# Attention probabilities transposed in two 64-row halves with one copy, and VectorE's and GpSimd's side work placed anew

**Profile.** How to read it: one execution, slowest core, us unless ns; L and a number is a source line. 1 busy time by engine, 2 the same in 40 slices (tenths; PEclk the granted TensorE clock), 3 DMA queues, 4 the chain that set the end, 5 groups by cost and what they waited for, 6 DMA issues and landing times. The chain is left out here.

```text
span 4853.8 us, 106163 instructions
## 1 busy us (share of the span) xinstructions
PE 4657.3 (96%) x41612; PEld 3253.9 (67%) x41612; DVE 3661.4 (75%) x6947; ACT 2853.7 (59%) x5313; POOL 1985.1 (41%) x2463
## 2 busy tenths in 40 slices
PE   7999999999999999989999889999999998989999
PEld 5666766667777677766666656666666666656666
DVE  7988888986666666679998777877787757846555
ACT  6888988889999899878888811111111113122111
POOL 1111111117777777731010067777777771200000
PEclk9999999999999999999999989999999999999999
DMA  3211221111121112111111042121221220132553
GB/s 100 65 56 61 63 60 53 52 48 55 54 55 55 46 52 57 53 53 48 55 46 48 29 108 60 56 56 56 56 59 54 56 50 29 36 117 104 204 199 148
DMA packets 220176, 329.26 MB, mean 68 GB/s; under 512 B 84256, under 2 KB 149024, under 8 KB 216480
## 3 DMA queue, kind: packets, MB, share of 16 engines
q1 hardware_dynamic: 168000, 295.04, 18.5%
q0 software_dynamic: 49152, 26.63, 3.4%
q10 hardware_dynamic: 2528, 0.79, 0.1%
HBM read 201.80 MB, written 103.74 MB: 63 GB/s over the span
## 5 line engine op out<-in xcount | busy, mean ns | idle before, releaser
L491 DVE CUSTOM_DVE_ANT_0 sc<-ps,mb 128x1024 f32<-128x1024 f32 x1024 | 1245.9, 1221 | 485.6 <-PE ps L765 282.6
L402 ACT ACTIVATE pT<-ps 128x512 f32<-128x512 f32 x2048 | 1112.3, 598 | 237.0 <-PE ps L774 233.5
L971 ACT ACTIVATE x_hid<-x_ps,x_b 128x512 f32<-128x512 f32 x512 | 350.9, 687 | 1477.8 <-PE x_ps L962 1477.7
L394 ACT ACTIVATE sc<-sc,top 128x1024 f32<-128x1024 f32 x1024 | 1182.9, 1155 | 48.3 <-DVE top L491 44.2
L774 PEld LDWEIGHTS ps<-ident,sc 128*128 128x128 f32 x8192 | 896.1, 141 | 454.1 <-issue 436.3
L774 PE MATMUL ps<-ident,sc 128*128 128x128 f32 x8192 | 1108.2, 278 | 0.5 <-ACT pT L402 0.5
L1124 POOL DMA_INDIRECT m_G<-tab_scratch,m_arena x768 | 905.7, 1179 | 263.1 <-issue 226.0
L962 PE MATMUL x_ps<-x_xT,x_w 128*128 128x512 f32 x2048 | 925.4, 599 | 18.7 <-PEq L1486 10.5
L980 PE MATMUL x_ps<-x_w,x_hid 128*128 128x256 f32 x4096 | 937.2, 381 | 0.0
L980 PEld LDWEIGHTS x_ps<-x_w,x_hid 128*128 128x128 f32 x4096 | 765.9, 190 | 151.0 <-issue 59.6
L315 POOL DMA_INDIRECT cells_scratch<-skey,sidx x624 | 618.9, 992 | 216.0 <-issue 216.0
(11 more groups left out here) (235 smaller groups left out, 4522.8 us busy)
## 6 DMA issues: line engine op xcount, KB each, us to landing
adjb<-in_adj SPq DMA_DIRECT2D x128, 512.0 KB
early_scratch<-x_y SPq DMA_DIRECT2D x92, 512.0 KB
l_early<-early_scratch SPq DMA_DIRECT2D x23, 2048.0 KB, 8.4
xb<-in_x SPq DMA_DIRECT2D x128, 128.0 KB, 3.9
qd<-qf SPq DMA_DIRECT2D x128, 128.0 KB
x_scratch<-xb SPq DMA_DIRECT2D x128, 128.0 KB
xnT_scratch<-xn2T SPq DMA_DIRECT2D x32, 512.0 KB, 4.6
x_xT<-xnT_scratch SPq DMA_DIRECT2D x32, 512.0 KB, 5.3
```

The costliest lines, as they stand in the source:

```text
L394: act.activation(sc[:, u % SCR, :], sc[:, u % SCR, :], ACT.Exp, bias=top[:, u % 16:u % 16 + 1], scale=-1.0, accum_out=den[:, u % 16:u % 16 ...
L402: act.activation(pT[:, u % PTR, half * 512:half * 512 + 512], ps[:, T0 + half, :], ACT.Copy).then_inc(s_pc, 1)
L491: dve.tensor_tensor_reduce(out=sc[:, u % SCR, :], in0=ps[:, at:at + 2, :].rearrange("p b n -> p (b n)"), in1=mb[:, T % 4, :], scale=1.0, s ...
L971: act.activation(self.hid[:, n % 2, f, :], self.ps[:, f % 2, :], ACT.Gelu, bias=self.b1[:, n % NE, f:f + 1]).then_inc(self.s_act, 1)
```

**Starting point.**

| | before |
|---|---|
| median of 3 runs | 4857.08 us (4853.83 to 4857.93) |
| profiled execution, span | 4855.54 us, 4853.8 us |
| TensorE matmul busy | 4657.3 us (96%) |
| weight loads busy | 3253.9 us (67%) |
| VectorE busy | 3661.4 us (75%) |
| ScalarE busy | 2853.7 us (59%) |
| GpSimd busy | 1985.1 us (41%) |
| transposes of the probabilities | 8192 matmuls, 1108.2 us busy |
| copies of the transposed | 2048, 1112.3 us busy, 598 ns each |

**Computes.**

```python
# x: (16, 1024, 256) f32, adj: (16, 1024, 1024) int32, 8 heads of 32
x = x + attention(layernorm(x), adj)       # softmax over the neighbours that adj allows, f32
x = x + ffn(layernorm(x), edge_index)
# ffn: scores from attention over 1048576 edges (gather, softmax by target, sum), layernorm, mean over heads,
#      top 2 of 4 experts by score, out = sum of gate * (gelu(x @ W1 + b1) @ W2 + b2)
```

**Patch.** A unit's probabilities are transposed by sixteen matmuls, two at a time: rows 0 to 63 into the first bank and rows 64 to 127 into the second. One copy takes both banks and puts the halves side by side. VectorE's norms, mask and edge work move to other units of the tile, mostly behind the odd ones; the four steps on the table's coefficients are spread over two tiles, and the buckets begin 16 units into their stage and not 8. Masks are made by GpSimd except in the "cells" stage. The scatter issues 13 transfers in each tile and no longer one or two groups of eight.

```diff
+        def masked_by_pool(j):
+            return j >= 2 and EDGE_WORK[(j - 2) // TN] != "cells"
...
+            def make_mask(j):                         # GpSimd
+                pool.wait_ge(s_adj[j % 2], times(j, 2))
+                if j >= 4:
+                    pool.wait_ge(s_mx, H * (j - 3))
+                pool.tensor_scalar(mb[:, j % 4, :], adjb[:, j % 2, :], 0, -MASKED, ALU.is_equal, ALU.mult).then_inc(s_mask[1], 1)
...
+                if T + 2 < TILES and masked_by_pool(T + 2):
+                    make_mask(T + 2)
...
-                    for k in range(GROUPS * (T - first) // slots_of, GROUPS * (T - first + 1) // slots_of):
-                        scatter(k)
+                    for m in range(ROW_CAP * (T - first) // slots_of, ROW_CAP * (T - first + 1) // slots_of):
+                        scatter(m)
...
-                for half in range(2):
-                    act.wait_ge(s_pt, 2 * u + half + 1)
-                    act.activation(pT[:, u % PTR, half * 512:half * 512 + 512], ps[:, T0 + half, :], ACT.Copy).then_inc(s_pc, 1)
+                act.wait_ge(s_pt, 2 * u + 2)
+                act.activation(pT[:, u % PTR, :].rearrange("p (c r n) -> p r c n", c=TN, r=2), ps[:, T0:T0 + 2, :].rearrange("p r (c n) -> p r c n", c=TN),
+                               ACT.Copy).then_inc(s_pc, 1)
...
+            COEFFICIENTS = (7, 9, 11, 15)
...
+            BUCKET_LAG = 2 * H
+            SHARES = (1, 1, 0, 2, 1, 0, 1, 2)
...
+                u, end = u // H * H + sum(SHARES[:u % H]), u // H * H + sum(SHARES[:u % H + 1])
...
-                    if k == 2:
+                    if k == 3:
                         if 0 <= T - 3 < TILES:
                             second_norm(T - 3)
                         if 0 <= T - 2 < TILES:
                             second_measure(T - 2)
-                    if k == 4:
+                    if k == 5:
                         if T + LN_LEAD < TILES:
                             first_norm(T + LN_LEAD)
                         if T + LN_LEAD + 1 < TILES:
                             first_measure(T + LN_LEAD + 1)
-                    if k == 6 and T + 2 < TILES:
+                    if k == 7 and T + 2 < TILES and not masked_by_pool(T + 2):
                         make_mask(T + 2)
...
+                    for step, at in enumerate(COEFFICIENTS):
+                        R = T - 4 - at // H
+                        if k == at % H and 0 <= R < TILES and R % TN == TN - 1:
+                            coefficients(R // TN, step)
...
                 pe.wait_ge(s_exp, u + 1)
+                if u:
+                    pe.wait_ge(s_pc, u)
                 for c in range(TN):
-                    if u and c % 4 == 0:
-                        pe.wait_ge(s_pc, 2 * u - 1 + c // 4)
-                    last = pe.transpose(ps[:, T0 + c // 4, (c % 4) * P:(c % 4 + 1) * P], sc[:, u % SCR, c * P:(c + 1) * P], ident[:, :])
-                    if c % 4 == 3:
-                        last.then_inc(s_pt, 1)
+                    for r in range(2):
+                        rows = slice(64 * r, 64 * r + 64)
+                        last = pe.transpose(ps[:, T0 + r, 64 * c:64 * c + 64], sc[rows, u % SCR, c * P:(c + 1) * P], ident[rows, rows])
+                        if c == TN - 1:
+                            last.then_inc(s_pt, 1)
```

More of the change, by code:

```diff
@@ L143, in attention_phase @@
         s_tabo = [sem(f"s_tabo{n}") for n in range(2)]
-        s_xn, s_preT, s_xnT, s_v, s_vt, s_kq, s_kqc, s_xbo, s_mask = (
-            sem("s_" + n) for n in ("xn", "preT", "xnT", "v", "vt", "kq", "kqc", "xbo", "mask"))
+        s_xn, s_preT, s_xnT, s_v, s_vt, s_kq, s_kqc, s_xbo = (
+            sem("s_" + n) for n in ("xn", "preT", "xnT", "v", "vt", "kq", "kqc", "xbo"))
+        s_mask = [sem("s_mask0"), sem("s_mask1")]
         s_sc, s_mx, s_exp, s_pt, s_pc, s_pv, s_oc = (sem("s_" + n) for n in ("sc", "mx", "exp", "pt", "pc", "pv", "oc"))
@@ L178, in bank_of_projection, with masked @@
             return T0 + n % 2 if n < KQ_LEAD else B7
+        def masked_by_pool(j):
+            return j >= 2 and EDGE_WORK[(j - 2) // TN] != "cells"
+        def masked(j):
+            mine = masked_by_pool(j)
+            return s_mask[mine], sum(masked_by_pool(n) == mine for n in range(j + 1))
         def of_kq(n):
@@ L198, in load_adj @@
                 if j >= 2:
-                    sp.wait_ge(s_mask, j - 1)
+                    sp.wait_ge(*masked(j - 2))
                 sp.dma_start(adjb[:, j % 2, :], d.adj[b, t * P:(t + 1) * P, :]).then_inc(s_adj[j % 2], 16)
@@ L248, in _ @@
             load_segment(1)
-            for T in range(TILES + 6):
+            for T in range(TILES + 7):
                 at = T - EDGE_WORK.index("buckets") * TN
@@ L271, in _ @@
                     sp.dma_start(d.xnT[half // 2, :, :, half % 2 * 512:half % 2 * 512 + 512], xn2T[:, half % 2, :, :]).then_inc(s_xnTo[half % 2], 16)
-                j = T - 5
+                j = T - 6
                 if 0 <= j < TILES and j % TN == TN - 1:
@@ L302, in add_bo, with stage_keys @@
                 pool.tensor_tensor(xb[:, j % (2 * TN), :], xb[:, j % (2 * TN), :], bo[:, :], ALU.add).then_inc(s_xbo, 1)
-            def scatter(k):
+            def make_mask(j):
[3 more added lines that the diff above has]
+                pool.tensor_scalar(mb[:, j % 4, :], adjb[:, j % 2, :], 0, -MASKED, ALU.is_equal, ALU.mult).then_inc(s_mask[1], 1)
+            def stage_keys(k):
                 b = k % 2
@@ L313, in scatter @@
                 pool.tensor_tensor(dummy[:, 1:2], dummy[:, 0:1], dummy[:, 0:1], ALU.add).then_inc(s_stage, 1)
-                for c in range(WORD):
-                    pool.indirect_dma_start(d.cells, bass.IndirectOffsetOnAxis(ap=sidx[:, b, c:c + 1], axis=0), skey[:, b, c:c + 1], None,
-                                            bounds_check=P * CELLS - 1, oob_is_err=False).then_inc(s_scat[b], 16)
+            def scatter(m):
+                b, c = m // WORD % 2, m % WORD
+                if c == 0:
+                    stage_keys(m // WORD)
+                pool.indirect_dma_start(d.cells, bass.IndirectOffsetOnAxis(ap=sidx[:, b, c:c + 1], axis=0), skey[:, b, c:c + 1], None,
+                                        bounds_check=P * CELLS - 1, oob_is_err=False).then_inc(s_scat[b], 16)
             setup(1, pool.memset(ident[:, :], 0.0))
@@ L472, in make_mask @@
                 dve.wait_ge(s_adj[j % 2], times(j, 2))
-                dve.tensor_scalar(mb[:, j % 4, :], adjb[:, j % 2, :], 0, -MASKED, ALU.is_equal, ALU.mult).then_inc(s_mask, 1)
+                dve.tensor_scalar(mb[:, j % 4, :], adjb[:, j % 2, :], 0, -MASKED, ALU.is_equal, ALU.mult).then_inc(s_mask[0], 1)
             def take_values(j):
@@ L484, in mask_and_maximum @@
                 if u % H == 0:
-                    dve.wait_ge(s_mask, T + 1)
+                    dve.wait_ge(*masked(T))
                 if u % 2 == 0:
@@ L529, in take_table, with coefficients @@
                 dve.tensor_copy(tab[:, b % 2, t, 0:GC], ps[:, B6, 2 * P:2 * P + GC]).then_inc(s_tab, 1)
[L530 to L536, removed]
+            COEFFICIENTS = (7, 9, 11, 15)
+            def coefficients(b, step):
+                mine, n = tab[:, b % 2, :, :], step // 2
+                if step == 0:
+                    dve.wait_ge(s_tab, TN * (b + 1))
+                if step % 2 == 0:
+                    link(dve.tensor_tensor(tmp16[:, :, :], mine[:, :, 0:GC], att[:, n, None, :].to_broadcast([P, TN, GC]), ALU.mult))
+                else:
+                    link(dve.tensor_reduce(mine[:, :, GC + 4 * n:GC + 4 * n + 4], tmp16[:, :, :].rearrange("p t (h e) -> p t h e", h=4),
+                                           AX_X, ALU.add))
+                if step == 3:
                     dve.sem_inc(s_tabs, 1)
@@ L640, in bucket_step @@
                         dve.sem_inc(s_bucket, 1)
+            BUCKET_LAG = 2 * H
+            SHARES = (1, 1, 0, 2, 1, 0, 1, 2)
             def edges_within(b, u):
                 work = EDGE_WORK[b]
+                u, end = u // H * H + sum(SHARES[:u % H]), u // H * H + sum(SHARES[:u % H + 1])
                 if work == "segments":
-                    first, end = SEGMENTS[b]
+                    first, last = SEGMENTS[b]
                     each = 7 + SEG_CAP // 4
-                    for m in range((end - first) * each * u // 64, (end - first) * each * (u + 1) // 64):
+                    for m in range((last - first) * each * u // 64, (last - first) * each * end // 64):
                         segment_step(first + m // each, m % each)
@@ L650, in edges_within @@
                     each = 2 * len(ROWS) + 17
-                    for m in range(each * u // 64, each * (u + 1) // 64):
+                    for m in range(each * u // 64, each * end // 64):
                         if m < 2 * len(ROWS):
@@ L656, in edges_within @@
                 elif work == "buckets":
-                    each, turns = 2 + BSEG_CAP // 4, 64 * EDGE_WORK.count("buckets") - H
```

(9 more changed lines are left out.)

**Estimate beforehand.** The prediction took TensorE to bound the kernel while scatters run, with small waits for VectorE elsewhere. Its terms, +74 +20 -70, gave some +24 us and a forecast of 4,878 us, range 4,700 to 4,940.

**Outcome.** Run time went down by 2.2%.

The changed kernel takes 4746.38 us (4745.03 to 4746.96), against 4856.61 us before: a ratio of 0.9775 (0.9763 to 0.9787), 110 us faster. The time lies inside the predicted range, but on the other side of the kernel before than forecast.

The account below looks back on a forecast made before the run.

Parts of the forecast that it names:

- credited this with 70 us: VectorE's moved work shortens the loop from scores to maximum to scores: 70 us off TensorE's idle time, scatter stall included.
- a unit keeps eight load times: In a unit's transposes, paired 64-row loads still take 0.107 us; only the last matmul shrinks, by 0.05 us.
- +74 us: Array shape changes around the transposes: six of eight units lose about 0.11 us, two gain 0.05 us; +74 us.
- +20 us: ScalarE's single copy of a unit's transposes starts some 0.4 us later, costing about 20 us.
- The two costs: Around the transposes: changes of array shape at +74 us and the later start of the single copy at about +20 us.
- The rival named in the prediction: 64-row loads or pairing shorten transposes until ScalarE or GpSimd's scatter binds: about 4,640 us; chance of any faster result 0.36.

**Why the prediction was wrong in direction.**

**The main cause of the gain: VectorE's and GpSimd's side work, arranged so that TensorE waits less for the maxima.** The scores of the next pair of units need the maxima of both units of this pair. What VectorE does between the two maxima lengthens that loop; what it does behind the second fills the time in which TensorE makes the next scores. The moved side work alone, with the old transposes, takes 4783.1 us, 72 us of the 110; TensorE's wait for the maxima falls from 73.0 to 9.3 us (200 to 2600 us), and between 1200 and 1900 us TensorE is busy without a break. The prediction credited this with 70 us. Mechanism and size were right. In the finished kernel the places alone are worth 53 us: with norms, masks and edge work back on their old units it takes 4799.5 us. The other moves (masks on GpSimd, coefficients spread, buckets later, scatter spread) bring 49 us beside the new transposes (4848.1 to 4799.5 us) and were not tried apart.

**The step that failed: "a unit keeps eight load times".** The prediction held that loads of 64 rows by 128 columns still recur every 0.107 us, a pair at a time, so that the transposes gain nothing but 0.05 us at the end of a unit, while +74 us follow from changes of array shape and +20 us from the later copy. That pairs run side by side was right; their pace was not. The profile after shows a unit's sixteen loads in 0.57 us. One load lasts 0.139 us, so eight pairs start 0.062 us apart ((0.57 - 0.139) by 7), where loads of 128 rows started 0.109 us apart. From a unit's first load to the next operation, one such stretch took 0.64 us in the kernel after and 0.98 us with the old transposes. With the halves one behind the other, and all else as after, the kernel takes 4901.1 us and not 4746.4 us: the term that the prediction put at nothing is worth 155 us. The 0.107 us had been read from the old transposes, where a load of 128 columns and the streaming of 128 columns behind it cannot be told apart, and from full f32 matmuls, each of which makes two loads in the trace (16384 for the 8192 products with the values). It does not hold for transposes of 64 rows, which make one load and stream 64 columns. Whether the shorter stream or a shorter load sets their 0.06 us was not separated.

The Trainium skill, page "TensorE: Matmul & The Clock Gate", section "LDWEIGHTS (loading the stationary operand)", gives a load's time in ns as its columns by 1.2, whatever the rows; for 128 columns that is an estimate of 107 ns. The scores' loads agree (two of 32x128 in one row group start 0.11 us apart, at 1394.89 and 1395.00 us in the kernel before). The transposes' do not: with one half behind the other, sixteen loads of 64x128 start 0.05 us apart on average ((0.88 - 0.138) by 15), and 0.06 us apart within one row group. The measurement decides.

**The two costs came out near their sum, in part by luck.** With the two halves in turn, so that a unit's transposes take about as long as before, the kernel takes 118 us more than with the old transposes and the same side work (4901.1 and 4783.1 us). The prediction's two costs came to 94 us (its own terms for the shapes give 72 and not 74). The starts of the loads in these two traces show where the 118 us lie. From the last load ahead of the transposes to their first one, 0.22 us became 0.52 us behind the matmuls with `wv` (120 times) and 0.11 us became 0.33 us behind the transposes of the reciprocals (127 times), together about 65 us, where +74 us were predicted for the changes of shape. The prediction had spread them over six units in eight at 0.11 us each; two units in eight bear them, and behind the transposes losses and gains even out. Behind the scores 0.94 us became 1.06 us (511 times), about 62 us, three times the +20 us for the copy: there the transposes wait for the one copy of the unit before, for which TensorE's wait is 42.0 us with the halves in turn. Pairing the halves then takes off 155 us, down to 4746.4 us. So this half of the change is +118 - 155 = -37 us on top of the side work, where the prediction had +94 us. The Trainium skill, page "TensorEngine Tiling (Array Packing)", section "Key Properties", states that a change of tiling mode drains TensorE. The loader's new idle of 0.33 us between the `wv` matmuls of 128 rows and the transposes agrees; behind the transposes, ahead of the scores of 32 rows, the loader's gap is under 0.1 us.

**Why the faster transposes do not bring 348 us.** By the two stretches above, 0.34 us a unit by 1024 units would be 348 us. Alone in the kernel before, the faster transposes bring 7 us (4848.1 against 4855.1 us): VectorE's loop binds, and TensorE's wait for the maxima rises from 73.0 to 189.3 us. Beside the moved side work they bring 37 us, and the starts of the loads account for it: summed over all units, first load to next operation falls by 171 us (1044 to 873 us), and the stretch ahead of the transposes grows by 137 us (604 to 741 us), by the costs above. The 171 are not 348 us because the operation behind the transposes often waits: where it needs one of ScalarE's copies of the norms, it starts 1.24 us and not 0.64 us behind the first load (the median of those units). Two waits bind in the kernel after:

- GpSimd's scatter. VectorE's second norm needs a deviation that GpSimd computes between scatters, and waits 121.8 us for it, 14.3 us before. With half of the scatter's transfers left out the kernel takes 4706.7 us, 40 us less, and a tile in the scatter stage falls from 20.6 to 20.1 us and, later in the stage, from 21.3 to 20.3 us.
- ScalarE's order. TensorE waits 0.5 us twice in a tile for a copy of a transposed norm that stands behind an exponential in ScalarE's queue. With the two copies ahead of it the kernel takes 4716.4 us, 30 us less, and then the maxima are waited for again (133.2 us, from 43.5).

The rival named in the prediction, shorter transposes with a floor at ScalarE or GpSimd and 4,640 us, had the right mechanism for the transposes and overstated the gain by 106 us: it counted neither the costs ahead of the transposes nor VectorE's loop and the queue order as floors.

**What to carry to other kernels.**

When several engines pass a tile around a loop, first ask what one engine does between the two results that another needs together: moving that work behind the second result costs no busy time (VectorE was busy 3623 us with the old places and with the new), and here its 53 us were worth more than the 37 us from cutting a third off TensorE's transposes. A faster step is paid out only up to the next wait, so undo each half of a change by itself before naming its price. A pace read from one kind of matmul should not be lent to another: look for a row of the same kind, or call the term open in both directions.

**What the runs showed of the hardware that was not expected.**

- f32 transposes of 64 rows by 128 columns, which make one load each, start their loads 0.06 us apart in a row group, and two row groups run side by side (sixteen loads in 0.57 us). Transposes of 128 rows start theirs 0.109 us apart, and full f32 matmuls, which make two loads each, 0.11 us apart.
- The mask (128x1024, int32 to bf16) takes 0.707 us on VectorE and 3.687 us on GpSimd. Outside the scatter stage GpSimd has room for it: with the masks it is busy 65.41 of 200 us (800 to 1000 us).
- One copy of 128x1024 from PSUM on ScalarE takes 1.021 us; two of 128x512 take 598 ns each but overlap, 1.08 us for both on the timeline before.
